# A constant scale in the attention's exponentials, with queries and keys scaled by a factor and its reciprocal

**Trace summary.** The page is one execution under the profiler, slowest core; times in us unless marked ns, Lnnn a source line. Parts: engine busy times, 40 slices in busy tenths (PEclk is TensorE's granted clock), DMA queues, the critical chain, the costliest instruction groups (busy, mean ns, idle before and its releaser), DMA issues.

```text
span 3587.1 us, 70069 instructions
## 1 busy us (share of the span) xinstructions
PE 3277.3 (91%) x23470; PEld 2195.9 (61%) x23470; DVE 2191.1 (61%) x3442; ACT 1552.4 (43%) x2611; POOL 997.7 (28%) x933
## 2 busy tenths in 40 slices
PE   6799999999999999999999999958776988888876
PEld 5577777777777777777777777747562222222224
DVE  4555555555555555555555555545767988888846
ACT  2223223323332333223322332322533999999974
POOL 2243233333333333323323333312431000000004
PEclk9899999999999999999999999969897999999989
DMA  1200000000000000000000000020000111111101
GB/s 72 79 17 16 29 19 16 29 19 16 18 31 16 18 28 19 17 28 19 16 29 19 16 29 19 13 83 1 0 5 19 25 23 22 22 22 23 22 1 47
DMA packets 42618, 86.34 MB, mean 24 GB/s; under 512 B 12432, under 2 KB 17232, under 8 KB 38064
## 3 DMA queue, kind: packets, MB, share of 16 engines
q1 hardware_dynamic: 41968, 83.32, 7.5%
q10 hardware_dynamic: 576, 2.10, 0.1%
HBM read 60.99 MB, written 8.39 MB: 19 GB/s over the span
## 4 chain that ended last, share of the span: by engine, by line
PE 73%; ACT 8%; DVE 7%; issue 6%; SPq 2%; POOL 2%; DMA 1%; DVEq 0%; ACTq 0%; POOLq 0%
PE psum L657 19%; PE psum L642 18%; PE psum L718 10%; ACT pp L1643 6%; PE psum L412 5%; PE psum L704 3%; PE psum L738 3%; PE psum L699 3%; DVE m L1681 3%; PE psum L740 3%; PE psum L1596 2%; PE psum L688 2%; PE psum L1616 1%; SPq L1777 1%; PE psum L388 1%
## 5 line engine op out<-in xcount | busy, mean ns | idle before, releaser
L1681 DVE TENSOR_REDUCE m<-psum 128x1 f32<-128x1024 f32 x512 | 616.4, 1220 | 76.1 <-PE psum L1551 65.3
L1643 ACT ACTIVATE pp<-psum,e_scale 128x512 f32<-128x512 f32 x1024 | 632.9, 686 | 40.0 <-PE psum L1616 36.5
L806 ACT ACTIVATE kvt<-psum,w_down 128x512 f32<-128x512 f32 x256 | 175.9, 687 | 1000.4 <-PE psum L657 1000.4
L934 DVE SCALAR_TENSOR_TENSOR y<-gate,at 128x512 f32<-128x512 f32 x128 | 142.8, 1115 | 520.4 <-ACT at L824 520.4
L923 DVE TENSOR_TENSOR x<-psum,x 128x512 f32<-128x512 f32 x512 | 345.8, 689 | 177.9 <-PE psum L718 170.7
L1596 PE MATMUL psum<-pp,vst 128*32 128x256 f32 (+1 forms) x3840 | 323.5, 409 | 18.9 <-ACT xb L1651 16.8
L969 POOL TENSOR_TENSOR w_lo<-w_raw,w_hi 128x512 f16<-128x512 f32 x131 | 152.7, 1177 | 648.9 <-ACT w_hi L774 638.5
L657 PE MATMUL psum<-w_lo,xa_hi 128*128 128x256 f16 x2048 | 310.0, 274 | 0.0
L657 PE MATMUL psum<-w_hi,xa_hi 128*128 128x256 f16 x2048 | 307.7, 273 | 0.0
L657 PE MATMUL psum<-w_hi,xa_lo 128*128 128x256 f16 x2048 | 307.7, 273 | 0.0
L977 POOL TENSOR_SCALAR w_raw<-w_raw,w_up 128x512 f32<-128x512 f32 x132 | 211.7, 1621 | 279.7 <-DVE w_up L854 279.7
(11 more groups left out here) (252 smaller groups left out, 5746.1 us busy)
## 6 DMA issues: line engine op xcount, KB each, us to landing
w_raw<-in_w_heads SPq DMA_DIRECT2D x33, 1024.0 KB, 4.7
ow_raw<-in_ow_heads SPq DMA_DIRECT2D x32, 256.0 KB, 2.6
qst<-qkt_hi SPq DMA_DIRECT2D x256, 32.0 KB, 2.0
x<-in_x SPq DMA_DIRECT2D x4, 1024.0 KB, 14.0
dt_tab<-in_decay SPq DMA_DIRECT2D x32, 128.0 KB, 2.0
x_kept<-x SPq DMA_DIRECT2D x1, 4096.0 KB, 16.0
x_in<-x_kept SPq DMA_DIRECT2D x4, 1024.0 KB, 8.9
qst<-qkt_lo SPq DMA_DIRECT2D x128, 32.0 KB, 2.0
```

Of the source, the lines that this page charges most:

```text
L806: act.activation(kvt[:, r, 2 * half:2 * half + 2, :, :], PKV[half].rearrange("p (c a n) -> p c a n", c=2, a=2), ACT.Silu, scale=w_down[:, ...
L1643: act.activation(pp[:, 4 * (st % 2) + i, :], ST[(4 * st + i) % 3][:, :], ACT.Exp, scale=e_scale[:, 0:1]).then_inc(sem("probs"), 1)
L1681: dve.tensor_reduce(m1[:, col:col + 1], SB[slot_of(d, i)].rearrange("p h n -> p (h n)"), AX, ALU.max).then_inc(sem("max_read"), 1)
```

**Timings so far.**

- median of 3 runs: 3588.66 us (3584.97 to 3589.15)
- profiled execution, its own time: 3588.92 us
- its span: 3587.1 us
- busy in the span: TensorE: 3277.3 us (91%)
- VectorE: 2191.1 us (61%)
- ScalarE: 1552.4 us (43%)
- GpSimd: 997.7 us (28%)
- mean granted TensorE clock: 0.969

**Task.**

```python
x = L0_attn_hidden_states
x = x + 0.5 * _L0_ffn_ref(_layernorm(x), ...)
x = x + _L0_attn_ref(_layernorm(x), ...)         # linear attention, 32 heads of 128
x = x + 0.5 * _L0_ffn_ref(_layernorm(x), ...)
x = x + 0.5 * _L1_ffn_ref(_layernorm(x), ...)
x = x + _L1_attn_ref(_layernorm(x), ...)         # the block of the change
x = x + 0.5 * _L1_ffn_ref(_layernorm(x), ...)

def _L1_attn_ref(x, wq, bq, wk, bk, wv, bv):     # H=32, KV=8, D=16, REP=4
    xq = (x @ wq + bq).reshape(B, S, H, D)
    xk = (x @ wk + bk).reshape(B, S, KV, D)
    xv = (x @ wv + bv).reshape(B, S, KV, D)
    q = _rope(xq, cos, sin)
    k = _rope(xk, cos, sin)
    k = jnp.repeat(k, REP, axis=2)
    v = jnp.repeat(xv, REP, axis=2)
    scores = jnp.einsum('bqhd,bkhd->bhqk', q, k) / jnp.sqrt(jnp.float32(D))
    probs = jax.nn.softmax(scores.astype(jnp.float32), axis=-1)
    return jnp.einsum('bhqk,bkhd->bqhd', probs, v).reshape(B, S, E)
```

**Modification.** The exponentials take their scale as a number in the instruction, 1/sqrt(16), and no longer from a tile. Queries (four of the five column blocks of the turned tile) are multiplied by one factor and keys (the fifth) by its reciprocal, so that the product carries no scale. The factor is the square root of the ratio of two bounds, one for keys and one for queries. For that, the maxima of the weights and biases are taken for queries and keys apart, a second square root is taken on ScalarE, and each write of a high or low part becomes two instructions, one for queries and one for keys.

```diff
@@ qkv_act, qkv_dve, att_act: the core @@
+        EVEN = [(0, QF - 1, 0), (QF - 1, QF, 1)]
...
-            act.activation(s_sum[:, 1:2], s_sum[:, 0:1], ACT.Sqrt).then_inc(sem("att_root"), 1)
+            act.activation(s_sum[:, :], s_sum[:, :], ACT.Sqrt).then_inc(sem("att_root"), 1)
+            act.wait_ge(sem("att_sum"), 2)
+            act.activation(s_even[:, 0:1], s_ratio[:, 0:1], ACT.Sqrt).then_inc(sem("att_root"), 1)
...
-                act.activation(qkt_hi[:, :, t, :], QKT.rearrange("p (f n) -> p f n", f=QF), ACT.Copy,
-                               scale=s_up[:, 0:1]).then_inc(sem("qk_hi"), 1)
+                for f0, f1, n in EVEN:
+                    ins = act.activation(qkt_hi[:, f0:f1, t, :], QKT[:, f0 * P:f1 * P].rearrange("p (f n) -> p f n", n=P),
+                                         ACT.Copy, scale=s_even[:, n:n + 1])
+                ins.then_inc(sem("qk_hi"), 1)
...
-            chain(dve.tensor_reduce(w_top[:, :], stage[:, WQKV[0]:WQKV[1]].rearrange("p (a n) -> p a n", a=2), AX,
-                                    ALU.max, apply_absolute_value=True))
+            for n, (c0, c1) in enumerate(((0, H * HD), (H * HD, QK * HD))):
+                chain.beside(dve.tensor_reduce(w_top[:, n:n + 1], kc(WQKV)[:, :, c0:c1], XY, ALU.max,
+                                               apply_absolute_value=True))
+                chain(dve.tensor_reduce(b_top[:, n:n + 1], bqkv[:, c0:c1], AX, ALU.max, apply_absolute_value=True))
...
-            chain(dve.tensor_copy(s_sum[:, :], bank[7][:, 0:2]))
-            chain(dve.tensor_tensor(s_sum[:, 0:1], s_sum[:, 0:1], s_sum[:, 1:2], ALU.add))
-            dve.tensor_scalar(s_sum[:, 0:1], s_sum[:, 0:1], W_LEAST, None, ALU.max).then_inc(sem("att_sum"), 1)
+            dve.tensor_scalar(s_sum[:, :], bank[7][:, 0:2], W_LEAST, None, ALU.max).then_inc(sem("att_sum"), 1)
...
-            dve.reciprocal(s_up[:, :], s_down[:, :]).then_inc(sem("att_scale"), 1)
-            dve.scalar_tensor_tensor(e_scale[:, :], s_down[:, :], 1.0 / float(np.sqrt(HD)), s_down[:, :],
-                                     ALU.mult, ALU.mult).then_inc(sem("att_scale"), 1)
+            chain(dve.reciprocal(s_ratio[:, 1:2], s_sum[:, 0:1]))
+            dve.tensor_tensor(s_ratio[:, 0:1], s_sum[:, 1:2], s_ratio[:, 1:2], ALU.mult).then_inc(sem("att_sum"), 1)
+            dve.wait_ge(sem("att_root"), 2)
+            dve.reciprocal(s_even[:, 1:2], s_even[:, 0:1]).then_inc(sem("att_scale"), 1)
...
-                dve.scalar_tensor_tensor(qkt_lo[:, :, t, :], QKT.rearrange("p (f n) -> p f n", f=QF), s_up[:, 0:1],
-                                         qkt_hi[:, :, t, :], ALU.mult, ALU.subtract).then_inc(sem("qk_lo"), 1)
+                for f0, f1, n in EVEN:
+                    ins = dve.scalar_tensor_tensor(qkt_lo[:, f0:f1, t, :],
+                                                   QKT[:, f0 * P:f1 * P].rearrange("p (f n) -> p f n", n=P),
+                                                   s_even[:, n:n + 1], qkt_hi[:, f0:f1, t, :], ALU.mult, ALU.subtract)
+                ins.then_inc(sem("qk_lo"), 1)
...
                         act.activation(pp[:, 4 * (st % 2) + i, :], ST[(4 * st + i) % 3][:, :], ACT.Exp,
-                                       scale=e_scale[:, 0:1]).then_inc(sem("probs"), 1)
+                                       scale=1.0 / float(np.sqrt(HD))).then_inc(sem("probs"), 1)
```

More of the change, by code:

```diff
@@ L29 @@
 AX = mybir.AxisListType.X
+XY = mybir.AxisListType.XY
 P = 128
@@ L61 @@
 VW = 32
-S_TOP, S_ONE, ROPE_GROWS = 2.0 ** 13, 2.0 ** 15, 1.5
+S_ONE = 2.0 ** 15
 SENTINEL, TAKEN, TAKEN_LINE = -3.0e38, -3.3e38, -3.2e38
@@ L197, in program @@
         w_top = sb("w_top", [P, 2], where=tctx)
-        b_top = sb("b_top", [P, 1], where=tctx)
+        b_top = sb("b_top", [P, 2], where=tctx)
         s_sum = sb("s_sum", [P, 2], where=tctx)
-        s_up = sb("s_up", [P, 1], where=tctx)
-        s_down = sb("s_down", [P, 1], where=tctx)
-        e_scale = sb("e_scale", [P, 1], where=tctx)
+        s_ratio = sb("s_ratio", [P, 2], where=tctx)
+        s_even = sb("s_even", [P, 2], where=tctx)
         sctx = ExitStack()
@@ L1374, in weight_top_dve @@
             dve.wait_ge(sem("att_loaded"), ATT_LOADED)
-            chain(dve.tensor_reduce(w_top[:, :], stage[:, WQKV[0]:WQKV[1]].rearrange("p (a n) -> p a n", a=2), AX,
-                                    ALU.max, apply_absolute_value=True))
+            for n, (c0, c1) in enumerate(((0, H * HD), (H * HD, QK * HD))):
+                chain.beside(dve.tensor_reduce(w_top[:, n:n + 1], kc(WQKV)[:, :, c0:c1], XY, ALU.max,
+                                               apply_absolute_value=True))
+                chain(dve.tensor_reduce(b_top[:, n:n + 1], bqkv[:, c0:c1], AX, ALU.max, apply_absolute_value=True))
             chain(dve.tensor_tensor(w_top[:, :], w_top[:, :], w_top[:, :], ALU.mult))
-            chain(dve.tensor_reduce(b_top[:, :], bqkv[:, 0:QK * HD], AX, ALU.max, apply_absolute_value=True))
             dve.sem_inc(sem("att_top"), 1)
@@ L1410, in qkv_dve @@
             dve.wait_ge(sem("att_bound"), 1)
-            chain(dve.tensor_copy(s_sum[:, :], bank[7][:, 0:2]))
-            chain(dve.tensor_tensor(s_sum[:, 0:1], s_sum[:, 0:1], s_sum[:, 1:2], ALU.add))
-            dve.tensor_scalar(s_sum[:, 0:1], s_sum[:, 0:1], W_LEAST, None, ALU.max).then_inc(sem("att_sum"), 1)
+            dve.tensor_scalar(s_sum[:, :], bank[7][:, 0:2], W_LEAST, None, ALU.max).then_inc(sem("att_sum"), 1)
             dve.wait_ge(sem("att_root"), 1)
-            chain(dve.tensor_scalar(s_sum[:, 1:2], s_sum[:, 1:2], 2.0 * float(np.sqrt(D)), None, ALU.mult))
-            chain(dve.tensor_tensor(s_sum[:, 1:2], s_sum[:, 1:2], b_top[:, :], ALU.add))
-            chain(dve.tensor_scalar(s_down[:, :], s_sum[:, 1:2], ROPE_GROWS / S_TOP, None, ALU.mult))
-            dve.reciprocal(s_up[:, :], s_down[:, :]).then_inc(sem("att_scale"), 1)
-            dve.scalar_tensor_tensor(e_scale[:, :], s_down[:, :], 1.0 / float(np.sqrt(HD)), s_down[:, :],
-                                     ALU.mult, ALU.mult).then_inc(sem("att_scale"), 1)
-            dve.wait_ge(sem("att_scale"), 2)
+            chain(dve.tensor_scalar(s_sum[:, :], s_sum[:, :], 2.0 * float(np.sqrt(D)), None, ALU.mult))
+            chain(dve.tensor_tensor(s_sum[:, :], s_sum[:, :], b_top[:, :], ALU.add))
+            chain(dve.reciprocal(s_ratio[:, 1:2], s_sum[:, 0:1]))
+            dve.tensor_tensor(s_ratio[:, 0:1], s_sum[:, 1:2], s_ratio[:, 1:2], ALU.mult).then_inc(sem("att_sum"), 1)
+            dve.wait_ge(sem("att_root"), 2)
+            dve.reciprocal(s_even[:, 1:2], s_even[:, 0:1]).then_inc(sem("att_scale"), 1)
+            dve.wait_ge(sem("att_scale"), 1)
             def rotated(t, s):
```

**Outcome.** Run time went down by 0.7%.

The changed kernel takes 3561.78 us (median of 4 runs, 3560.90 to 3562.81) and the kernel before, beside it, 3587.76 us: the ratio is 0.993, with a 95% interval of 0.9918 to 0.9943, or 26.0 us less. The profiled execution's span went from 3587.1 to 3559.2 us.

A forecast was written before the change was run, and what follows sets the result against it. The prediction took ScalarE, VectorE and TensorE as nearly level within steps. Gains of 8 us in steps and 18 us at units' ends, less 5 us for split writes and a hop, made 21 us off: 3568 us, range 3538 to 3585.

The forecast's parts named there:

- The exponential would fall from 686 to 597 ns: Attention's exponentials on ScalarE: each falls to about 597 ns, 89 ns off each of 1,024, or 91 us of ScalarE time.
- a step gains 0.03 us: Runs of attention steps: three engines nearly level, so some 0.03 us gained a step, 8 us over 256 steps.
- The rest, 18 us: Ends of the 32 units, where ScalarE also empties PSUM and VectorE idles about 80 us: 18 us of it gained.
- The split writes and one more hop in the preparation: Projections and preparation: 0.25 us more for each of 16 tiles, VectorE's low part split, one more hop: 5 us added.

**Why the forecast hit the time and missed the place.**

The time was hit by luck: the forecast put the gain in the wrong place, and its errors cancelled.

The main cause: the exponential with a constant scale takes 596 ns where the one with its scale in a tile took 686, and one exponential's latency stands in each half step of the attention, in a loop through PSUM. A half step runs from one pair of TensorE's products for the transposed scores to the next; there are two in a step and 16 in a unit. Such a pair of products needs the bank that the first exponential of the pair before it frees, and that exponential needs the products of its own pair. Half steps went from 1.29 and 1.20 us to 1.20 and 1.11, plain units of eight steps (those without an extra wait) from 22.05 to 20.84. With only the first exponential of each pair put back on the tile, the kernel took 3584.98 us, as before the change (ratio 0.9996, 0.9987 to 1.0006); with only the second, 3560.86 us. Both runs give ScalarE the same number of slower exponentials, so it is the latency in the loop that counts and not the sum of ScalarE's work. Of some 92 us taken from ScalarE's exponentials, the half in second ones was worth about 3 us (0.09 us a unit, an estimate from plain units of 20.93 and 20.84 us).

Point by point:

- *The exponential would fall from 686 to 597 ns, since the price hangs on the operand.* Right: 596.
- *Within a run of steps ScalarE, VectorE and TensorE are nearly level, so a step gains 0.03 us, 8 us in all.* Wrong, and this is the step that failed. A step gained 0.18 us (2.49 to 2.31). The forecast took two merged rows of the timeline, ten exponentials in 6.25 us and six maxima in 7.41 us, as two engines with no time to spare. A merged row can hold waits, and spans in it can overlap. Before, seven maxima in a row took 8.60 us, one every (8.60 - 1.22) / 6 = 1.23 us; after, seven took 7.98 us, one every 1.13, with the same 1.22 us each. VectorE had followed the loop's pace and did not set it; whether it could keep up a shorter pace than 1.13 is not shown. The Trainium skill, "Perfetto Trace Analysis", section "Optimizing Scalar/DVE Operations", says that part of a profiled ScalarE or VectorE latency overlaps with the next instruction; the trace agrees, with maxima of 1.22 us started 1.13 us apart. ScalarE had room too: a second exponential started 0.58 us after the first (3005.12 to 3005.70), the next pair's first only 0.62 us after that.
- *The rest, 18 us, comes from the ends of units, where ScalarE also empties PSUM and a faster ScalarE catches up.* Wrong: there was a net loss. ScalarE empties PSUM in or beside four of a unit's 16 half steps, the third and the ninth to eleventh. In a plain unit these four took 7.19 us before and 7.09 after: the third gained 0.09, but the ninth and tenth went from 1.29 + 2.32 to 1.23 + 2.46. In the third unit of each key head more than the whole gain of the unit was given back: seven such units took 160.6 us before and 164.6 after. The chain of copies that brings the next head's keys did not get shorter with the steps (12 copies of queries were issued ahead of 6 of keys, 11.31 us in all, before and after), so TensorE met it earlier and waited 14.0 us where it had waited 9.0. With the keys' copies issued first, the wait was gone and the kernel took 3543.04 us.
- *The split writes and one more hop in the preparation add 5 us.* Right in kind, about half in size or less. From the last write of the block ahead to the attention's first score product it is 150.4 us in both kernels with unsplit writes (the one before, and the one before with the constant alone) and 152.1 to 153.4 in the four with split writes, 1.7 to 2.9 more. Of that the extra hop is hardly a part: the scale is ready 11.93 us after that write where it was at 11.86. The projections stand at about 2606 to 2728 us of the span, earlier than the section on the time before has them, and the attention's first score product at 2756.62 us before and 2759.20 after. The kernel before with the constant alone, which leaves out the factor that undoes the scale of queries and keys, took 3557.20 us (3552.82 to 3565.39); that does not contradict this cost and does not narrow it.

The sum closes on the two profiled executions, whose spans differ by 27.9 us (the medians by 26.0). Between the attention's first score product and its last 28.9 us were gained (711.4 to 682.5): 38.7 in the 12 half steps of every unit that only go with the loop, 2.1 in the other four of all units but the seven third ones, less 11.9 lost there in those seven. The later start costs 2.6, and 1.6 were gained behind the last score product. The forecast of 21 us less was near because its two main errors lay on opposite sides: a step's gain six times too small, and a gain at the units' ends that was a loss.

**What to carry to other kernels.**

Ask whether an engine that looks full in a merged timeline is limited by its throughput or is one link of a loop: add up the loop (products, wait, first exponential, wait) and compare it with the period. In the loop of this kernel the exponential between a bank's filling and its release counted with its whole latency, and the other one hardly at all, so take operands read through pointers out of such an instruction first. When steps get shorter, look for transfers whose lead is counted in steps: here their chain of issues kept its length (11.31 us), and it was met as a longer wait.

**What the runs showed that was not expected.**

The wait for the keys costs more than the time TensorE stands still. After five of the seven waits in the changed kernel TensorE's granted clock fell. One such wait on TensorE's timeline:

```profile
2984.77 0.39 PE L1623 MATMUL psum<-qst,kst 50*128 50x512 f16 x2
2987.03 0.39 PE L1558 MATMUL psum<-kst,qst 48*128 48x512 f16 x2 [1.87 <-DMA kst<-qkt_lo]
2987.35 0.75 PE L1603 MATMUL psum<-pp,vst 128*32 128x256 f32 x8
...
2989.00 1.08 PE L1603 MATMUL psum<-pp,vst 128*32 128x256 f32 x8
...
2990.10 1.12 PE L1583 MATMUL psum<-ident,xb 128*128 128x128 f32 x4
```

and the busy time by engine in stretches of 4 us about it and after other waits of the same kernel (us, then PE, PEld, DVE, ACT, POOL busy with instructions in brackets, PEclk as the share of full speed, the DMA engines' busy share, GB/s):

```profile
2980.00:2984.00 4.00, 3.80 (x40) 1.26 (x40) 4.00 (x4) 3.75 (x8) 0.00 (x0) 1.00 0.23 50
2984.00:2988.00 4.00, 2.13 (x24) 0.51 (x20) 2.43 (x5) 2.27 (x5) 0.00 (x0) 0.97 0.15 33
2988.00:2992.00 4.00, 4.00 (x33) 1.47 (x29) 2.11 (x3) 2.01 (x5) 0.00 (x0) 0.61 0.00 0
...
3159.00:3163.00 4.00, 3.84 (x41) 1.41 (x41) 3.13 (x3) 2.48 (x6) 0.00 (x0) 1.00 0.00 0
3244.00:3248.00 4.00, 4.00 (x25) 1.17 (x26) 2.45 (x2) 1.30 (x3) 0.00 (x0) 0.50 0.00 0
```

Eight products with the values, 0.64 us in a plain step, took 1.08 us, and four transposes 1.12 where they take 0.66. The clock is at the lower of its two levels, 1.2 of 2.4 GHz, for the whole of the stretch from 3244 us and for most of that from 2988. The two third units without a fall took 22.07 and 22.30 us, the five with one 23.1 to 25.4. A wait of 1.86 us ahead of 3159 us brought no fall, one of 1.85 ahead of 3244 did, so its length alone does not decide. In the kernel before only the longest of the waits, 2.31 us, stood ahead of a fall (0.62 in the 4 us after it); with only the second exponentials put back on the tile only the longest did, 3.46 us, and the other six, of 1.76 to 2.01 us, did not. What decides is open. With the keys' copies first the mean granted clock from 2774 to 3424 us was 1.00, against 0.98 in the changed kernel's attention.

The third units took 19.0 us less with that order (164.6 to 145.6). The two waits without a fall had lengthened their units by 1.21 and 1.43 us, 0.66 less than the waits themselves. At that rate the seven waits, 14.0 us, cost 9.4 us and the falls of the clock the other 9.6 (an estimate).
